# First-attention scores over 128 and 64 channels, the mask joined to the row extreme on VectorE

## The chip, the cores and the metric

The kernel runs on one core of one Trainium2 chip. The metric is the device time of one execution in microseconds, the median of three runs. Names used below: PE is TensorE's matmul, PEld its weight load, DVE VectorE, ACT ScalarE, POOL GpSimd, SP the queue that issues most DMAs.

## The reference

32 images of 128 tokens with 192 channels pass a tokeniser (convolution over 7 tokens, a pointwise matrix, layer norm, relu), then an attention without learned keys, a feed-forward block, a second attention and a second feed-forward block. Only the first attention is changed:

```python
Q = xn[:, None, :, :] * W_qk[None, :, None, :]              # 12 heads, 192 channels
attn = jnp.einsum('bhse,bhte->bhst', Q, Q) / math.sqrt(eb)
attn = jnp.where(causal[None, None], attn, -jnp.inf)
attn = jax.nn.softmax(attn, axis=-1)
out = jnp.einsum('bhst,bhte->bhse', attn, Vv) * N_reg      # Vv = xn - avg_wte
out = out.transpose(0, 2, 1, 3).reshape(xb, sb, H * eb) @ W_o.T
```

So the scores of a head are `xn diag(W_qk^2) xn^T / sqrt(192)`: 192 channels are contracted, for 12 heads of 128 x 128 scores per image.

## The kernel before

Four phases follow each other: `mixing_phase` (tokeniser and first attention, to about 620 us), the first feed-forward with its class experts, the second attention, the second feed-forward. The order of work on each engine is written out by hand, with semaphores between the engines. Only `mixing_phase` changes.

It goes through the images one at a time (`step(k, ...)` on each engine, 32 steps), as a pipeline: in step k image k is scored, image k-1 gets its weighted sum, image k+1 is transposed and scaled, and image k+2 goes through tokeniser and layer norms. Per step:

- **PE** (`step`, after line 630): `scores` of image k; `transpose_probs` of k-1 (12 transposes, L608); `pointwise` of k+2; `transpose_xn` of k+1, which makes `xs` (three transposes, L575) and `xt` (channels by tokens, from a high and a low part of `xn`, L581 and L583); `value_products` of k into the banks of `ring` (five groups, L619 and L620); `attend` of k-1 (L625).
- **scores** (L595, L598): three groups of four heads, each a bank of 512 columns. A group is one matmul that lays the mask (-1e30 above the diagonal) into the bank and two matmuls over 96 channels each. An fp32 matmul is two instructions in the trace, one in fp32r is one.
- **DVE** (`step`, after line 369): adds the attention of k-2 to `h` (L367); three times one convolution instruction (L305; for later images, up to step 25) and one `row_max` (L356, one reduction of a whole group); `take_xs` (L346), layer norm 1 (L310 to L321), `scale_0` (L350: `ys`, that is `xt` times W_qk^2 per head, first 96 channels), layer norm 2 (L327 to L336), `inverse_sum` (L361, L363), `low_part` (L341, the low part of `xn`).
- **ACT**: `exps` of the three groups (L498, per head an ACTIVATE with a row sum, which is followed by a read of the accumulator), `take_probs_t` (L492), `take_xt` (L486), `take_g` (L505), `relu` (L478), `high_part` (L482).
- **POOL**: two pieces of the `wte` sum by accumulating DMA (L241, until step 23), the powers for the layer norms (L245, L249), `scale_1` (L253, `ys` of the other 96 channels) and `normalise` (L258, probabilities times the inverse sum).

A bank of scores is free for image k+1 when `exps` has read it (`exp_ready`). `take_xs` waits for PE's transposes, and `value_products` needs the bank that `take_xs` frees for its third group.

Of the kernel before, what the change touches and what calls it, by code (L numbers as in the profile page):

```python
# [12 lines left out]
DC = D // 2  # L13
# [44 lines left out]
def mixing_phase(nc, io, keep):  # L58
# [3 lines left out]
    with ExitStack() as ctx:  # L62
# [23 lines left out]
        wqk = sb("wqk", [DC, 2, H])  # L86
        nreg = sb("nreg", [L, 1])
        mask = sb("mask", [L, L])
        maskr = sb("maskr", [L, L], F32R)
# [9 lines left out]
        xn = [sb(f"xn{q}", [L, 2 * D], F32R) for q in range(2)]  # L99
        xs = [sb(f"xs{q}", [L, 3, L], F32R) for q in range(2)]  # L100
        xt = [sb(f"xt{q}", [DC, 2, L]) for q in range(2)]
        ys = sb("ys", [DC, 2, H, L])
# [57 lines left out]
        maskr_ready = sem("maskr_ready")  # L160
# [29 lines left out]
        POOL_IMAGES = 16  # L190


# [18 lines left out]
        def _(sp):  # L211
# [9 lines left out]
            sp.dma_start(wqk[:], io["w_qk"].rearrange("(c p) h -> p c h", c=2)).then_inc(first_in, 16)  # L221
# [16 lines left out]
        def _(pool):  # L238
# [12 lines left out]
            def scale_1(k, q):  # L251
                pool.wait_ge(xt_ready, k + 1)
                nc.gpsimd.tensor_tensor(ys[:, 1], xt[q][:, 1, None, :].to_broadcast([DC, H, L]),  # L253
                                        wqk[:, 1, :, None].to_broadcast([DC, H, L]), ALU.mult).then_inc(ys1_ready, 1)
# [39 lines left out]
        def _(dve):  # L294
# [44 lines left out]
            def low_part(k, q):  # L339
                dve.wait_ge(xn_hi, k + 1)  # L340
                nc.vector.scalar_tensor_tensor(xn[q][:, D:2 * D], hc[:, q], rstd2[:, q:q + 1], f32(xn[q][:, 0:D]),  # L341
                                               ALU.mult, ALU.subtract).then_inc(xn_lo, 1)

# [4 lines left out]
            def scale_0(k, q):  # L348
                dve.wait_ge(xt_ready, k + 1)
                nc.vector.tensor_tensor(ys[:, 0], xt[q][:, 0, None, :].to_broadcast([DC, H, L]),  # L350
                                        wqk[:, 0, :, None].to_broadcast([DC, H, L]), ALU.mult).then_inc(ys0_ready, 1)

            def row_max(k, q, j):

                dve.wait_ge(s_ready, 3 * k + j + 1)
                nc.vector.tensor_reduce(nmax[:, q, HG * j:HG * j + HG], s_ps[:, j, :].rearrange("p (h l) -> p h l", l=L),  # L356
                                        AX.X, ALU.max, negate=True).then_inc(nmax_ready, 1)
# [43 lines left out]
            dve.wait_ge(first_in, 16 * 7)  # L401
            nc.vector.tensor_copy(identr[:], ident[:]).then_inc(identr_ready, 1)
            nc.vector.tensor_copy(maskr[:], mask[:]).then_inc(maskr_ready, 1)
            nc.vector.tensor_tensor(wqk[:], wqk[:], wqk[:], ALU.mult).then_inc(wqk_sq, 1)
            dve.wait_ge(wqk_sq, 1)
            nc.vector.tensor_scalar(wqk[:], wqk[:], float(D) ** -0.5, None, ALU.mult).then_inc(wqk_sq, 1)
# [68 lines left out]
        def _(act):  # L475
# [4 lines left out]
            def high_part(k, q):  # L480
                act.wait_ge(hc_ready, k + 1)
                nc.scalar.activation(xn[q][:, 0:D], hc[:, q], ACT.Identity, scale=rstd2[:, q:q + 1]).then_inc(xn_hi, 1)  # L482

            def take_xt(k, q):
                act.wait_ge(xt_in_bank, k + 1)
                nc.scalar.activation(xt[q][:].rearrange("p c l -> p (c l)"), o_ps[0:DC, 0:2 * L],  # L486
                                     ACT.Copy).then_inc(xt_ready, 1)
# [69 lines left out]
        def _(pe):  # L557
# [13 lines left out]
            def transpose_xn(k, q, used, back2):  # L571
                pe.wait_ge(xn_lo, k + 1)
# [7 lines left out]
                for c in range(2):  # L580
                    nc.tensor.matmul(o_ps[0:DC, L * c:L * c + L], xn[q][:, DC * c:DC * c + DC], identr[:],  # L581
                                     start=(c == 0), stop=False, skip_group_check=True)
                    ins = nc.tensor.matmul(o_ps[0:DC, L * c:L * c + L], xn[q][:, D + DC * c:D + DC * c + DC],  # L583
                                           identr[:], start=False, stop=(c == 1), skip_group_check=True)
                ins.then_inc(xt_in_bank, 1)

            def scores(k, q):
                if k == 0:
                    pe.wait_ge(maskr_ready, 1)
# [1134 lines left out]
```

## Time and profile before

| | us |
|---|---|
| runs | 1137.36, 1140.38, 1139.64; median 1139.64 |
| the profiled execution's own time | 1140.29 |
| its span (first to last instruction) | 1138.5 |
| PE / PEld / DVE busy in the span | 1057.2 / 893.7 / 848.1 |
| ACT / POOL busy in the span | 597.2 / 387.7 |

A busy share is a mean over four phases with different limits. PE's busy time is modelled at the end of each matmul, so a busy PE need not be at its peak; where its instructions follow each other without an idle entry, their start-to-start times are what they cost. On DVE an instruction starts somewhat before the one ahead of it ends, so there too start-to-start times are the cost.

### The profile page before, as it was taken

What the parts mean: (1) busy time and instruction counts of PE and PEld (TensorE: products, weight loads), DVE (VectorE), ACT (ScalarE), POOL (GpSimd) and SP (SyncE); (2) the same over time, 40 slices, a digit from 0 to 9 for tenths busy, and PEclk for the clock granted to TensorE, in tenths of its full rate; (3) what the DMA queues carried; (4) which work ended last, traced back from release to release, by engine and by line L of the source; (5) the groups of instructions that cost most, each with busy time, mean ns of one, the idle gap of its engine ahead of it and who ended that gap; (6) DMA issues with size and microseconds to landing.
All of it is one profiled execution on the core that took longest, in us unless ns stands there. A gap on an engine that the chain in (4) does not pass through costs nothing. (4 is left out here: it accounts for less than half of the span.)

```text
span 1138.5 us, 21380 instructions
## 1 busy us (share of the span) xinstructions
PE 1057.2 (93%) x8036; PEld 893.7 (78%) x8036; DVE 848.1 (74%) x1610; ACT 597.2 (52%) x1762; POOL 387.7 (34%) x280
## 2 busy tenths in 40 slices
PE   2799999999999999999995799999699999969998
PEld 1467778778777787777864799989588888869998
DVE  7878778887888878876788899805477777558884
ACT  1564655646546455465552555624256676546554
POOL 2546555555565554543534222200200022011110
PEclk9899999999999999999999799859799999989999
DMA  9953544535445354000000900000200000000001
GB/s 213 221 112 60 108 84 83 111 62 105 89 79 111 70 97 84 1 1 1 1 1 3 236 1 0 0 1 5 64 3 2 3 3 3 2 1 29 28 21 35
DMA packets 25026, 60.73 MB, mean 53 GB/s; under 512 B 3190, under 2 KB 16107, under 8 KB 24556
## 3 DMA queue, kind: packets, MB, share of 16 engines
q0 software_dynamic: 7056, 38.54, 17.6%
q1 hardware_dynamic: 17884, 21.02, 7.6%
q8 instruction: 57, 0.93, 0.3%
q14 instruction: 29, 0.24, 0.1%
HBM read 56.11 MB, written 3.15 MB: 52 GB/s over the span
## 5 line engine op out<-in xcount | busy, mean ns | idle before, releaser
L498 ACT ACTIVATE probs<-s_ps,nmax 128x128 f32<-128x128 f32 x384 | 134.4, 372 | 141.0 <-DVE nmax L356 141.0
L598 PE MATMUL s_ps<-ys,xt 96*128 96x512 f32 x384 | 183.5, 600 | 0.0
L619 PE MATMUL ring<-w,xs 128*128 128x512 f32 (+1 forms) x640 | 165.1, 380 | 1.5 <-ACT probs_t L492 1.5
L619 PEld LDWEIGHTS ring<-w,xs 128*128 128x128 f32 x640 | 115.7, 192 | 25.3 <-ACT probs_t L492 1.7
L625 PE MATMUL o_ps<-g,probs_t 128*128 128x192 f32 x768 | 130.2, 326 | 1.0 <-ACT probs_t L492 1.0
L1076 ACT ACTIVATE gf_f<-hid_ps_f,b 128x256 f32<-128x256 f32 x192 | 79.4, 464 | 94.0 <-PE hid_ps_f L1155 91.0
L1153 PE MATMUL hid_ps_f<-xs_f,w 128*128 128x256 f32 x768 | 122.1, 291 | 6.2 <-DVE xs_f L924 6.2
L598 PEld LDWEIGHTS s_ps<-ys,xt 96*128 96x128 f32 x384 | 73.9, 192 | 67.1 <-issue 63.0
L625 PEld LDWEIGHTS o_ps<-g,probs_t 128*128 128x128 f32 x768 | 124.3, 190 | 1.2 <-issue 1.2
L245 POOL TENSOR_TENSOR rstd<-mv,nhalf 128x1 f32<-128x1 f32 x32 | 61.1, 1910 | 183.4 <-DVE mv L314 183.4
L1153 PEld LDWEIGHTS hid_ps_f<-xs_f,w 128*128 128x128 f32 x768 | 108.6, 197 | 6.8 <-issue 3.7
L258 POOL TENSOR_TENSOR probs<-probs,rinv 128x1536 f32<-128x1536 f32 x32 | 88.1, 2752 | 51.2 <-DVE rinv L363 51.1
L505 ACT ACTIVATE g<-ring 128x512 f32<-128x512 f32 (+1 forms) x160 | 84.9, 551 | 24.5 <-PE ring L620 20.8
L863 POOL TENSOR_TENSOR rstd_f<-mv_f,nhalf 128x2 f32<-128x2 f32 x32 | 29.1, 910 | 193.6 <-DVE mv_f L907 193.6
L253 POOL TENSOR_TENSOR ys<-xt,wqk 96x1536 f32<-96x1536 f32 x32 | 90.9, 2842 | 9.8 <-ACT xt L486 9.8
L341 DVE SCALAR_TENSOR_TENSOR xn<-hc,rstd,xn 128x192 fp32r<-128x192 f32 x32 | 88.6, 2770 | 3.5
L930 DVE TENSOR_TENSOR gl_f<-gf_f,gh_f 128x512 fp32r<-128x512 f32 x96 | 73.7, 792 | 21.0 <-ACT gh_f L1081 18.1
L1449 ACT ACTIVATE probs_t_a<-bank_a 128x384 f32<-128x384 f32 x128 | 55.6, 490 | 62.4 <-PE bank_a L1510 62.3
L498 ACT ACTIVATION_READ_ACCUMULATOR probs<-s_ps,nmax 128x1 f32 x384 | 81.2, 212 | 0.0
L1375 DVE TENSOR_REDUCE nmax_a<-bank_a 128x3 f32<-128x384 f32 x128 | 62.5, 551 | 20.3 <-PE bank_a L1495 20.3
L305 DVE SCALAR_TENSOR_TENSOR conv<-x_pad,taps,conv 96x512 f32<-96x512 f32 (+1 forms) x108 | 73.7, 699 | 4.4 <-ACT conv L512 4.4
L321 DVE SCALAR_TENSOR_TENSOR ypre<-ytmp,rstd,ln_b 128x192 f32<-128x192 f32 x32 | 74.4, 2326 | 1.1
(190 smaller groups left out, 2163.7 us busy)
## 6 DMA issues: line engine op xcount, KB each, us to landing
wte_acc<-in_wte POOLq DMA_DIRECT2D x49, 768.0 KB, 9.7
cls_a<-in_a SPq DMA_DIRECT2D x10, 576.0 KB, 12.7
out<-h SPq DMA_DIRECT2D x16, 192.0 KB, 2.0
x_pad<-in_x SPq DMA_DIRECT2D x2, 1152.0 KB, 26.5
raw<-in_ffn_w SPq DMA_DIRECT2D x4, 384.0 KB, 7.8
g<-in_w_o SPq DMA_DIRECT2D x1, 1152.0 KB, 9.0
g<-in_w_o SPq DMA_DIRECT2D x2, 576.0 KB, 12.3
probs<-in_w_o SPq DMA_DIRECT2D x1, 1152.0 KB, 17.4
```

Source lines behind the costliest of these rows:

```text
L253: nc.gpsimd.tensor_tensor(ys[:, 1], xt[q][:, 1, None, :].to_broadcast([DC, H, L]), wqk[:, 1, :, None].to_broadcast([DC, H, L]), ALU.mult). ...
L258: nc.gpsimd.tensor_tensor(probs[:, q], probs[:, q], rinv[:, q, :, None].to_broadcast([L, H, L]), ALU.mult).then_inc(probs_ready, 1)
L305: nc.vector.scalar_tensor_tensor(dst, x_pad[:, c, first:last, t:t + L], taps[:, c, t:t + 1], dst, ALU.mult, ALU.add).then_inc(conv_step, 1)
L321: nc.vector.scalar_tensor_tensor(ypre[:], ytmp[:], rstd1[:, q:q + 1], ln_b[:], ALU.mult, ALU.add).then_inc(ypre_ready, 1)
L341: nc.vector.scalar_tensor_tensor(xn[q][:, D:2 * D], hc[:, q], rstd2[:, q:q + 1], f32(xn[q][:, 0:D]), ALU.mult, ALU.subtract).then_inc(xn_l ...
L498: ins = nc.scalar.activation(probs[:, q, i, :], s_ps[:, j, L * (i % HG):L * (i % HG) + L], ACT.Exp, bias=nmax[:, q, i:i + 1], accum_out=rs ...
L505: nc.scalar.activation(g[q][:, lo:hi], ring[G_BANK[j]][:, 0:hi - lo], ACT.Copy).then_inc(bank_free[G_BANK[j]], 1)
L598: ins = nc.tensor.matmul(s_ps[:, j, :], xt[q][:, c, :], ys[:, c, HG * j:HG * j + HG, :].rearrange("p h l -> p (h l)"), start=False, stop=( ...
L619: nc.tensor.matmul(ring[b][:, 0:hi - lo], stack[i], w5[:, i, lo:hi], start=(i == 0), stop=False)
L625: ins = nc.tensor.matmul(o_ps[:, 0:D], probs_t[:, j, :], g[q][:, D * j:D * j + D], start=(j == 0), stop=(j == H - 1))
L1076: ins = nc.scalar.activation(gf[:, c, :], hid_ps[i][:, T2 * (c % 2):T2 * (c % 2) + T2], ACT.Gelu, bias=b1[:, c:c + 1])
L1153: nc.tensor.matmul(bank[:, at:at + T2], w1[:, s, cols], xs[q][:, s % 3, :], start=(s == 0), stop=False)
```

## The change

The scores are contracted over 128 and 64 channels. `xn` gets a second copy of its last 64 channels, twice side by side, so that after the transposition they lie on partitions 0 to 63 and again on 64 to 127. The scale of the 128 channels stays on DVE (12 heads), the one of the 64 channels on POOL covers heads 0 to 3 and 8 to 11 on the lower partitions and heads 4 to 7 on the upper ones (8 x 128 columns). The mask matmul and `maskr` go; DVE adds the mask while it finds the row extreme, head by head, and writes the masked scores back to the bank. Scores are negated (the scale has a minus sign, the mask is +1e30, the extreme is a minimum, the exponential has scale -1). ACT takes its work in another order. `w_qk` is loaded by five DMAs in place of one. Left out below: declarations, and the change of a wait from `k + 1` to `2 * k + 2` where `xn_hi` and `xn_lo` are now raised twice per image.

```diff
@@ loads (SP)
-            sp.dma_start(wqk[:], io["w_qk"].rearrange("(c p) h -> p c h", c=2)).then_inc(first_in, 16)
+            sp.dma_start(wqk[:, 0, :], io["w_qk"][0:L]).then_inc(first_in, 16)
+            for at, heads in HALF_HEADS:        # ((0, (0, 8)), (64, (4, 8)))
+                for i, lo in enumerate(heads):
+                    sp.dma_start(wqk[at:at + 64, 1, HG * i:HG * i + HG],
+                                 io["w_qk"][L:D, lo:lo + HG]).then_inc(first_in, 16)
@@ scale_1 (POOL)
-                nc.gpsimd.tensor_tensor(ys[:, 1], xt[q][:, 1, None, :].to_broadcast([DC, H, L]),
-                                        wqk[:, 1, :, None].to_broadcast([DC, H, L]), ALU.mult).then_inc(ys1_ready, 1)
+                nc.gpsimd.tensor_tensor(ys_half[:], xt[q][:, 1, None, :].to_broadcast([L, 2 * HG, L]),
+                                        wqk[:, 1, 0:2 * HG, None].to_broadcast([L, 2 * HG, L]),
+                                        ALU.mult).then_inc(ys1_ready, 1)
@@ low_part (DVE), one more instruction; high_part (ACT) likewise
+                nc.vector.scalar_tensor_tensor(twice(xn[q], 1), hc[:, q, None, L:D].to_broadcast([L, 2, 64]),
+                                               rstd2[:, q:q + 1], f32(twice(xn[q], 0)), ALU.mult,
+                                               ALU.subtract).then_inc(xn_lo, 1)
+                nc.scalar.activation(twice(xn[q], 0), hc[:, q, None, L:D].to_broadcast([L, 2, 64]), ACT.Identity,
+                                     scale=rstd2[:, q:q + 1]).then_inc(xn_hi, 1)
@@ scale_0 (DVE)
-                nc.vector.tensor_tensor(ys[:, 0], xt[q][:, 0, None, :].to_broadcast([DC, H, L]),
-                                        wqk[:, 0, :, None].to_broadcast([DC, H, L]), ALU.mult).then_inc(ys0_ready, 1)
+                nc.vector.tensor_tensor(ys[:], xt[q][:, 0, None, :].to_broadcast([L, H, L]),
+                                        wqk[:, 0, :, None].to_broadcast([L, H, L]), ALU.mult).then_inc(ys0_ready, 1)
@@ row_max (DVE)
-                nc.vector.tensor_reduce(nmax[:, q, HG * j:HG * j + HG], s_ps[:, j, :].rearrange("p (h l) -> p h l", l=L),
-                                        AX.X, ALU.max, negate=True).then_inc(nmax_ready, 1)
+                for i in range(HG):
+                    head = s_ps[:, j, L * i:L * i + L]
+                    ins = nc.vector.tensor_tensor_reduce(head, head, mask[:], 1.0, 3e38, ALU.add, ALU.min,
+                                                         nmax[:, q, HG * j + i:HG * j + i + 1])
+                ins.then_inc(nmax_ready, 1)
@@ set-up (DVE): maskr goes, 11 loads are waited for, the scale of wqk is negated
-            dve.wait_ge(first_in, 16 * 7)
+            dve.wait_ge(first_in, 16 * FIRST_LOADS)
-            nc.vector.tensor_copy(maskr[:], mask[:]).then_inc(maskr_ready, 1)
...
@@ exps, step (ACT)
                     ins = nc.scalar.activation(probs[:, q, i, :], s_ps[:, j, L * (i % HG):L * (i % HG) + L],
-                                               ACT.Exp, bias=nmax[:, q, i:i + 1], accum_out=rsum[:, q, i:i + 1])
+                                               ACT.Exp, bias=nmax[:, q, i:i + 1], scale=-1.0,
+                                               accum_out=rsum[:, q, i:i + 1])
...
-                exps(k, q, 0)
-                exps(k, q, 1)
                 if back1:
                     take_probs_t(k - 1)
+                exps(k, q, 0)
                 if ahead1:
                     take_xt(k + 1, 1 - q)
-                exps(k, q, 2)
+                exps(k, q, 1)
                 for j in range(5):
                     take_g(k, q, j)
+                    if j == 1:
+                        exps(k, q, 2)
@@ transpose_xn (PE): four matmuls as before, 128 columns of weights each
-                    nc.tensor.matmul(o_ps[0:DC, L * c:L * c + L], xn[q][:, DC * c:DC * c + DC], identr[:],
-                                     start=(c == 0), stop=False, skip_group_check=True)
...
+                        at = (D, L)[c] * part + (0, 2 * D)[c]
+                        ins = nc.tensor.matmul(o_ps[:, L * c:L * c + L], xn[q][:, at:at + L], identr[:],
...
@@ scores (PE)
-                    nc.tensor.matmul(s_ps[:, j, :], identr[:], maskr[:, None, :].to_broadcast([L, HG, L]),
-                                     start=True, stop=False)
-                    for c in range(2):
-                        ins = nc.tensor.matmul(s_ps[:, j, :], xt[q][:, c, :],
-                                               ys[:, c, HG * j:HG * j + HG, :].rearrange("p h l -> p (h l)"),
-                                               start=False, stop=(c == 1))
-                    ins.then_inc(s_ready, 1)
+                    nc.tensor.matmul(s_ps[:, j, :], xt[q][:, 0, :],
+                                     ys[:, HG * j:HG * j + HG, :].rearrange("p h l -> p (h l)"), start=True, stop=False)
+                for j, (at, lo) in enumerate(((0, 0), (64, 0), (0, HG))):
+                    nc.tensor.matmul(s_ps[:, j, :], xt[q][at:at + 64, 1, :],
+                                     ys_half[at:at + 64, lo:lo + HG, :].rearrange("p h l -> p (h l)"), start=False,
+                                     stop=True).then_inc(s_ready, 1)
```

## Rows read from the trace of the kernel before

**Rows 1.** Busy time in stretches: stretch, then us (instructions) per engine, clock, DMA.
```profile
200.00:300.00 100.00, 99.98 (x494) 76.54 (x493) 80.24 (x120) 57.08 (x210) 54.86 (x35) 1.00 0.51 95
```

**Rows 2.** Timeline of PEld, one step: start, duration, line, tile, shape, idle before.
```profile
250.72 0.19 PEld L595 LDWEIGHTS s_ps<-maskr,identr 128*128 128x128 f32 x1
...
251.54 0.19 PEld L598 LDWEIGHTS s_ps<-ys,xt 96*128 96x128 f32 x1 [0.24 <-issue]
251.97 0.19 PEld L598 LDWEIGHTS s_ps<-ys,xt 96*128 96x128 f32 x1 [0.24 <-issue]
...
256.30 0.14 PEld L608 LDWEIGHTS ring<-ident,probs 128*128 128x128 f32 x1 [0.24 <-issue]
...
268.37 0.19 PEld L595 LDWEIGHTS s_ps<-maskr,identr 128*128 128x128 f32 x1
```

**Rows 3.** Timeline of DVE, the same step.
```profile
253.54 0.34 DVE L367 TENSOR_TENSOR h<-o_ps,h 128x192 f32<-128x192 f32 x1
253.80 0.73 DVE L305 SCALAR_TENSOR_TENSOR conv<-x_pad,taps,conv 96x512 f32<-96x512 f32 x1
254.46 0.68 DVE L356 TENSOR_REDUCE nmax<-s_ps 128x4 f32<-128x512 f32 x1
255.06 0.73 DVE L305 SCALAR_TENSOR_TENSOR conv<-x_pad,taps,conv 96x512 f32<-96x512 f32 x1
...
259.17 0.56 DVE L346 CAST xs<-ring 128x384 fp32r<-128x384 f32 x1 [1.51 <-PE ring L575]
...
260.30 0.15 DVE L314 TENSOR_SCALAR mv<-mv 128x1 f32<-128x1 f32 x1
260.38 1.75 DVE L350 TENSOR_TENSOR ys<-xt,wqk 96x1536 f32<-96x1536 f32 x1
...
263.03 2.45 DVE L321 SCALAR_TENSOR_TENSOR ypre<-ytmp,rstd,ln_b 128x192 f32<-128x192 f32 x1
...
267.39 0.42 DVE L336 SCALAR_TENSOR_TENSOR hc<-h,mv,ln_w 128x192 f32<-128x192 f32 x1 [0.66 <-POOL rstd L249]
267.73 0.22 DVE L361 RECIPROCAL rinv<-rsum 128x12 f32<-128x12 f32 x1
...
268.33 2.93 DVE L341 SCALAR_TENSOR_TENSOR xn<-hc,rstd,xn 128x192 fp32r<-128x192 f32 x1
```

**Rows 4.** Waits from 100 to 500 us: us in total, times, longest.
```profile
DVE xs L346 <- PE ring L575: 34.6, 23, 1.5
```

**Rows 5.** Timeline of POOL, the same step.
```profile
262.52 2.75 POOL L253 TENSOR_TENSOR ys<-xt,wqk 96x1536 f32<-96x1536 f32 x1
...
268.30 2.75 POOL L258 TENSOR_TENSOR probs<-probs,rinv 128x1536 f32<-128x1536 f32 x1 [0.94 <-DVE rinv L363]
```

**Rows 6.** Timeline of ACT, the same step.
```profile
255.18 0.37 ACT L498 ACTIVATE probs<-s_ps,nmax 128x128 f32<-128x128 f32 x1 [4.52 <-DVE nmax L356]
255.44 0.19 ACT L498 ACTIVATION_READ_ACCUMULATOR probs<-s_ps,nmax 128x1 f32 x1
255.53 0.36 ACT L498 ACTIVATE probs<-s_ps,nmax 128x128 f32<-128x128 f32 x1
...
265.52 0.36 ACT L478 ACTIVATE h<-ypre 128x192 f32<-128x192 f32 x1 [1.86 <-DVE ypre L321]
```

**Rows 7.** Timeline of PEld in the second attention, K of 32 beside K of 128.
```profile
885.07 0.76 PEld L1495 LDWEIGHTS bank_a<-kt_a,qt_a 32*128 32x128 f32 x24 [0.23 <-issue]
885.82 0.79 PEld L1510 LDWEIGHTS bank_a<-qm_a,kt_a 32*128 32x128 f32 x24
...
887.82 0.75 PEld L1545 LDWEIGHTS bank_a<-kt_a,aqk_a 128*128 128x128 f32 x6
888.49 0.36 PEld L1554 LDWEIGHTS bank_a<-ident,o_sb_a 128*128 128x128 f32 x3
```

**Rows 8.** Timeline of SP's queue at the start.
```profile
4.96 0.43 SPq L221 DMA_DIRECT2D wqk<-in_w_qk  x1
```

**Rows 9.** Timeline of DVE in the tail of the phase.
```profile
591.42 0.69 DVE L356 TENSOR_REDUCE nmax<-s_ps 128x4 f32<-128x512 f32 x1 [0.64 <-PE s_ps L598]
```

More of the change, by code:

```diff
@@ L85, in mixing_phase @@
         ln_w = sb("ln_w", [L, D])
-        wqk = sb("wqk", [DC, 2, H])
+        wqk = sb("wqk", [L, 2, H])
         nreg = sb("nreg", [L, 1])
         mask = sb("mask", [L, L])
-        maskr = sb("maskr", [L, L], F32R)
         conv = [sb(f"conv{g}", [DC + 1, 2, QUAD, L]) for g in range(2)]
@@ L98, in mixing_phase @@
         hc = sb("hc", [L, 2, D])
-        xn = [sb(f"xn{q}", [L, 2 * D], F32R) for q in range(2)]
+        xn = [sb(f"xn{q}", [L, 2 * D + 2 * L], F32R) for q in range(2)]
         xs = [sb(f"xs{q}", [L, 3, L], F32R) for q in range(2)]
-        xt = [sb(f"xt{q}", [DC, 2, L]) for q in range(2)]
-        ys = sb("ys", [DC, 2, H, L])
+        xt = [sb(f"xt{q}", [L, 2, L]) for q in range(2)]
+        ys = sb("ys", [L, H, L])
+        ys_half = sb("ys_half", [L, 2 * HG, L])
         nmax = sb("nmax", [L, 2, H])
@@ L159, in mixing_phase @@
         s_ready = sem("s_ready")
-        maskr_ready = sem("maskr_ready")
         nmax_ready = sem("nmax_ready")
@@ L190, in mixing_phase, with twice @@
         POOL_IMAGES = 16
+        HALF_HEADS = ((0, (0, 2 * HG)), (64, (HG, 2 * HG)))
+        FIRST_LOADS = 11
+        def twice(x, part):
+            return x[:, 2 * D + L * part:2 * D + L * part + L].rearrange("p (a d) -> p a d", a=2)
         def conv_done(k):
@@ L339, in low_part @@
             def low_part(k, q):
-                dve.wait_ge(xn_hi, k + 1)
+                dve.wait_ge(xn_hi, 2 * k + 2)
                 nc.vector.scalar_tensor_tensor(xn[q][:, D:2 * D], hc[:, q], rstd2[:, q:q + 1], f32(xn[q][:, 0:D]),
                                                ALU.mult, ALU.subtract).then_inc(xn_lo, 1)
+                nc.vector.scalar_tensor_tensor(twice(xn[q], 1), hc[:, q, None, L:D].to_broadcast([L, 2, 64]),
+                                               rstd2[:, q:q + 1], f32(twice(xn[q], 0)), ALU.mult,
+                                               ALU.subtract).then_inc(xn_lo, 1)
             def take_xs(k, q):
@@ L400, in _ @@
             convolve(0, 0, TAP_STEPS)
-            dve.wait_ge(first_in, 16 * 7)
+            dve.wait_ge(first_in, 16 * FIRST_LOADS)
             nc.vector.tensor_copy(identr[:], ident[:]).then_inc(identr_ready, 1)
-            nc.vector.tensor_copy(maskr[:], mask[:]).then_inc(maskr_ready, 1)
-            nc.vector.tensor_tensor(wqk[:], wqk[:], wqk[:], ALU.mult).then_inc(wqk_sq, 1)
+            w_used = wqk[:].rearrange("p c h -> p (c h)")[:, 0:H + 2 * HG]
+            nc.vector.tensor_tensor(w_used, w_used, w_used, ALU.mult).then_inc(wqk_sq, 1)
             dve.wait_ge(wqk_sq, 1)
-            nc.vector.tensor_scalar(wqk[:], wqk[:], float(D) ** -0.5, None, ALU.mult).then_inc(wqk_sq, 1)
+            nc.vector.tensor_scalar(w_used, w_used, -float(D) ** -0.5, None, ALU.mult).then_inc(wqk_sq, 1)
             nc.vector.tensor_scalar(nneg[:], nreg[:], -1.0, None, ALU.mult).then_inc(nneg_ready, 1)
@@ L482, in high_part @@
                 nc.scalar.activation(xn[q][:, 0:D], hc[:, q], ACT.Identity, scale=rstd2[:, q:q + 1]).then_inc(xn_hi, 1)
+                nc.scalar.activation(twice(xn[q], 0), hc[:, q, None, L:D].to_broadcast([L, 2, 64]), ACT.Identity,
+                                     scale=rstd2[:, q:q + 1]).then_inc(xn_hi, 1)
             def take_xt(k, q):
                 act.wait_ge(xt_in_bank, k + 1)
-                nc.scalar.activation(xt[q][:].rearrange("p c l -> p (c l)"), o_ps[0:DC, 0:2 * L],
+                nc.scalar.activation(xt[q][:].rearrange("p c l -> p (c l)"), o_ps[:, 0:2 * L],
                                      ACT.Copy).then_inc(xt_ready, 1)
@@ L571, in transpose_xn @@
             def transpose_xn(k, q, used, back2):
-                pe.wait_ge(xn_lo, k + 1)
+                pe.wait_ge(xn_lo, 2 * k + 2)
                 wait_bank(0, used)
@@ L580, in transpose_xn @@
                 for c in range(2):
-                    nc.tensor.matmul(o_ps[0:DC, L * c:L * c + L], xn[q][:, DC * c:DC * c + DC], identr[:],
-                                     start=(c == 0), stop=False, skip_group_check=True)
-                    ins = nc.tensor.matmul(o_ps[0:DC, L * c:L * c + L], xn[q][:, D + DC * c:D + DC * c + DC],
-                                           identr[:], start=False, stop=(c == 1), skip_group_check=True)
+                    for part in range(2):
+                        at = (D, L)[c] * part + (0, 2 * D)[c]
+                        ins = nc.tensor.matmul(o_ps[:, L * c:L * c + L], xn[q][:, at:at + L], identr[:],
+                                               start=(c == 0 and part == 0), stop=(c == 1 and part == 1),
+                                               skip_group_check=True)
                 ins.then_inc(xt_in_bank, 1)
             def scores(k, q):
-                if k == 0:
-                    pe.wait_ge(maskr_ready, 1)
                 pe.wait_ge(ys0_ready, k + 1)
@@ L1710 @@
         "ident": np.eye(L, dtype=np.float32),
-        "mask": np.triu(np.full((L, L), -1e30, np.float32), 1),
+        "mask": np.triu(np.full((L, L), 1e30, np.float32), 1),
         "nreg": (1.0 / np.arange(1, L + 1, dtype=np.float32))[:, None].astype(np.float32),
```

## The prediction

> **What bounds the kernel now.** The change touches only the phase that runs to about 620 us, so I looked first at the busy time in stretches: PE is busy 99.98 of 100 us at full clock, while DVE is busy 80 and ACT 57 [rows 1]. Then the timeline of one step, engine by engine. PEld starts image k's scores at 250.72 and those of the next image at 268.37, so a step takes 17.65 us, and between them PE waits for no other engine; the scores themselves take from 250.72 to 256.30, which is 5.58 us [rows 2]. DVE's row shows how much room there is: in each step it waits once for PE, 1.51 us before it takes the transposed `xn` [rows 3], and so it does in all 23 steps between 100 and 500 us [rows 4]. Its other idle times (0.66 us and the like) are waits in its own chain with POOL and ACT and stay with it. So PE sets the step at 17.65 us, and DVE's chain alone would need 17.65 - 1.51 = 16.14 us: the cover over any work added to DVE is 1.51 us per step. The question is how much PE gives back and how much DVE takes.
>
> **PE.** A group of scores was a mask matmul and four instructions of 0.43 us (two fp32 matmuls, 251.54 to 251.97) [rows 2]. After, 128 channels cost 3 x 2 x 0.43 = 2.58 us. The 64 channels are again six instructions of 512 columns, but groups 0 and 1 lie on different partitions. Whether two such matmuls run beside each other the phase does not show; the second attention does, with 32 rows: 24 instructions of 128 columns start within 0.75 us (31 ns each), where full-height ones of the same width need (888.49 - 887.82) / 6 = 0.11 us [rows 7]. With three groups on two halves only one pair can overlap, so four slots in place of six: 1.72 us; without overlap it is 2.58. I take 1.72, as the nearest row overlaps. For the change of tile height I add 0.2 us, a little under the 0.23 us that PEld stood idle ahead of the 32-row burst [rows 7]. PE's step: 17.65 - 5.58 + 2.58 + 1.72 + 0.20 = 16.57 us; without overlap 17.43.
>
> The Trainium skill ("TensorEngine Tiling (Array Packing)", "Key Properties") says that changing the tiling mode drains TensorE, which the new scores do twice in every step. The trace agrees that it costs something, at most those 0.23 us, and by that rule nothing in the sum would change.
>
> **DVE, the row extreme.** Three reductions of 512 columns go, each 0.60 us from start to start (254.46 to 255.06) [rows 3]: -1.80 us. Twelve additions with a running minimum over 128 columns come. No row shows this operation, nor DVE writing a PSUM bank. From below: an addition of 192 columns out of PSUM costs 0.26 us (253.54 to 253.80) and the reduction 0.60 for 512, so a column costs (0.60 - 0.26) / 320 = 1.06 ns, and 128 columns without anything more 0.26 - 64 x 0.00106 = 0.19 us. From above: if the row result is a second instruction, as on ACT, where each exponential is followed by a read of the accumulator [rows 6], and nothing overlaps, it is the addition's whole duration, 0.34 - 0.07 = 0.27, and the 0.15 of a one-column instruction, 0.42 us [rows 3]. In between: 0.19 plus the 0.08 from start to start of a one-column instruction (260.30 to 260.38) [rows 3] is 0.27; ACT's pair of 128 columns costs 0.35 (255.18 to 255.53) [rows 6]. I take 0.30, near DVE's own rows and with a little of what the pair costs on ACT: 12 x 0.30 = 3.60 us.
>
> The Trainium skill ("VectorE: DVE Perf Modes", "Two Vector instructions with no wait between them") says that an op which also writes out its accumulator is two instructions; no run here shows it on DVE. Its page "Vector Engine (DVE) Microarchitecture Reference", "Measured stream behaviour on trn2", gives 1.0417 ns per column and about 75 ns per instruction; by that the pair would be an estimated 0.28 us, and the time below about 6 us shorter.
>
> **DVE, the rest.** The second `low_part` instruction comes after the first, which waits for POOL anyway: it ends at 268.33 + 2.93 = 271.26, 0.21 after POOL's `normalise` (268.30 + 2.75) [rows 3, 5]. So nothing hides it. The nearest row is L336, 192 columns with a per-row scalar, 0.34 us from start to start [rows 3]; less 64 columns, +0.27. The second `high_part` on ACT ends while POOL still runs: nothing. `scale_0` has 1536 columns as before: nothing. `scale_1` has 1024 in place of 1536: 2.75 x 2/3 = 1.83 us on POOL. DVE's `ypre` (L321) lasts 2.45 us only because it ends 0.21 after it (265.48 against 265.27) [rows 3, 5]: -0.92 us for DVE. ACT, which has to rectify `ypre` next, waits 1.86 us for it [rows 6] and does no more work than before, so its new order can follow; if it could not, part of the 0.92 would come back.
>
> DVE's step: 16.14 - 1.80 + 3.60 + 0.27 - 0.92 = 17.29 us, in general 13.69 + 12 t with t the cost of one masked minimum.
>
> **Sum.** With t = 0.30 DVE is the later engine: 17.29 against 16.57, and a step gains 0.36 us. What is late next is `take_xs`: PE will wait for the bank before its third group of value products, some 0.7 us per step. The convolution is in steps up to 25; leaving out 0 and 1, that is 24 x -0.36 = -8.6. In steps 26 to 29 DVE lacks three convolution instructions of 0.66 [rows 3], 15.31 us, and PE sets the step: 4 x (16.57 - 17.65) = -4.3. In the tail DVE sets the end; the row extremes of the last image cost 1.8 more there, less the 0.64 that it waited for PE [rows 9]: +1.2. At the start SP issues four more loads, 0.43 each [rows 8], ahead of the mask and the large loads: up to +1.7, against a shorter `scale_1` in the same chain, -0.9, and steps 0 and 1 lose the mask matmuls too: I take 0 for all of it, with 1.5 either way. Sum -11.7. The profiled execution took 1140.29, of which the span is 1138.5, and is 0.65 above the median: 1128.6 on its scale, 1128 on the median's.
>
> **How t carries it.** Each 0.01 us of t is 24 x 0.12 = 2.9 us. At 0.27 the time is 1119, at 0.33 a step costs what it did and 1137 is left from the late steps. At 0.24 or less PE is the bound.
>
> **Rivals.**
> A: DVE never becomes the bound (t at most 0.25, close to the bare 0.19). Then 28 x -1.08 = -30 and the tail +0.5: 1110. For it: immediates only, one input from SBUF, no wait between the twelve. Against: ACT's row shows that a row result is not free.
> B, on the other side: the twelve minima are slower than 0.34, because the result is read only once the addition has left the pipeline, or because each reads and writes the same PSUM bank. It decides from t = 0.34. At 0.35 a step costs 17.89, +0.24 x 24 = +5.8, with -4.3 and +1.8: 1143. At 0.42: 18.73, +26, -4 (steps 26 to 29 at 16.75), +2.6: 1164. For it: ACT's 0.35, and that no row shows DVE writing PSUM. Against: DVE's small instructions follow each other within 0.08.
> C: the halves of 64 channels do not overlap. PE's step is then 17.43, just above DVE's: 28 x -0.22 + 1.2 = -5, 1134, whatever t is below 0.31. Against: the 32-row burst.
>
> **Chances.** The forecast (t from 0.26 to 0.34, 1116 to 1139) 0.47, A 0.13, C 0.10, B 0.30. The range 1109 to 1160 holds A and B up to t = 0.40 and leaves out some 0.2; the forecast's own range is 1116 to 1139. A difference of under 0.3% (3.4 us) can't be told from none here. Faster: 0.42 of the forecast, A, and most of C, 0.63. Same: the rest of the forecast and of C and the lower end of B, 0.14. Slower: 0.23.
>
> **What would show it.** The masked minimum's start-to-start time on DVE, and whether an accumulator read stands behind each. DVE's 1.51 us wait before L346 gone, an idle entry on PE before the third group of value products, a step near 17.3 us that falls to about 16.6 once the convolutions end. The six 64-channel instructions within 1.7 to 1.9 us, two of them starting together. `ypre` at about 1.5 us in place of 2.45. The forecast is wrong if DVE's step is not the sum above, above all if t is not between 0.26 and 0.34.

## The result, and the profile after

| | before | after |
|---|---|---|
| median of four runs | 1138.81 us (1137.36 to 1140.38) | 1107.74 us (1106.77 to 1108.56) |
| ratio | | 0.9727 [0.9709, 0.9744] |
| span of the profiled execution | 1138.5 us | 1105.0 us |
| second layer's first statistic (end of the phase) | 622.08 us | 589.28 us |
| one step, images 2 to 25 | 17.65 us | 16.54 us |
| one step, images 26 to 29 | 17.59 us | 16.48 us |

The kernel became 31 us faster, 20 us more than predicted, and a little more than rival A gave (1110). A step is measured here from the first transpose of `probs` of one image to that of the next.

Busy time in the same stretch (stretch, us and instructions per engine, clock, DMA): PE is still always busy at a granted clock of 1.00, and DVE now works 86 of 100 us in place of 80 [rows 1].

```profile
200.00:300.00 100.00, 100.00 (x512) 75.95 (x511) 86.00 (x260) 59.23 (x223) 54.04 (x38) 1.00 0.51 97
```

PEld, one step (start, duration, line, shape, idle before), to be read against [rows 2]. The 128-channel matmuls follow each other at 0.43 us. The 64-channel ones start at 256.71, four of them within 0.30 us of loading: the first two groups run beside each other. The weights of the third are loaded at 257.25 and 257.68. The idle 0.76 us stand at the two changes of tile height. Scores start at 253.88 and end at 258.62.

```profile
253.88 0.35 PEld L614 LDWEIGHTS s_ps<-ys,xt 128*128 128x128 f32 x2
...
255.33 0.19 PEld L614 LDWEIGHTS s_ps<-ys,xt 128*128 128x128 f32 x1 [0.24 <-issue]
255.76 0.19 PEld L614 LDWEIGHTS s_ps<-ys,xt 128*128 128x128 f32 x1 [0.24 <-issue]
256.71 0.30 PEld L617 LDWEIGHTS s_ps<-ys_half,xt 64*128 64x128 f32 x4 [0.76 <-issue]
257.25 0.19 PEld L617 LDWEIGHTS s_ps<-ys_half,xt 64*128 64x128 f32 x1 [0.23 <-issue]
257.68 0.19 PEld L617 LDWEIGHTS s_ps<-ys_half,xt 64*128 64x128 f32 x1 [0.24 <-issue]
258.62 1.29 PEld L626 LDWEIGHTS ring<-ident,probs 128*128 128x128 f32 x12 [0.76 <-issue]
259.88 0.30 PEld L583 LDWEIGHTS y_ps<-pw,conv 97*128 97x128 f32 x2
...
263.66 0.77 PEld L637 LDWEIGHTS ring<-w,xs 128*128 128x128 f32 x4 [0.23 <-DVE xs L359]
```

DVE, the same step, against [rows 3]. Each masked minimum has a second record, the read of its accumulator, but that record starts together with the next minimum. A group therefore takes 259.82 - 258.86 = 0.96 us, 0.21 for the first and 0.25 for each other. No idle time stands ahead of L359 any more; before, it was 1.51 us.

```profile
258.20 0.73 DVE L315 SCALAR_TENSOR_TENSOR conv<-x_pad,taps,conv 96x512 f32<-96x512 f32 x1
258.86 0.28 DVE L371 CUSTOM_DVE_ANT_0 s_ps<-s_ps,mask 128x128 f32<-128x128 f32 x1
259.07 0.13 DVE L371 DVE_READ_ACCUMULATOR2_ANT nmax<- 128x1 f32 x1
259.07 0.32 DVE L371 CUSTOM_DVE_ANT_0 s_ps<-s_ps,mask 128x128 f32<-128x128 f32 x1
259.32 0.13 DVE L371 DVE_READ_ACCUMULATOR2_ANT nmax<- 128x1 f32 x1
259.32 0.32 DVE L371 CUSTOM_DVE_ANT_0 s_ps<-s_ps,mask 128x128 f32<-128x128 f32 x1
...
259.82 0.74 DVE L315 SCALAR_TENSOR_TENSOR conv<-x_pad,taps,conv 96x512 f32<-96x512 f32 x1
...
263.06 0.55 DVE L359 CAST xs<-ring 128x384 fp32r<-128x384 f32 x1
...
264.26 1.75 DVE L363 TENSOR_TENSOR ys<-xt,wqk 128x1536 f32<-128x1536 f32 x1
...
266.91 1.59 DVE L331 SCALAR_TENSOR_TENSOR ypre<-ytmp,rstd,ln_b 128x192 f32<-128x192 f32 x1
```

The waits from 100 to 500 us (us in total, times, longest), against [rows 4]: DVE waits for PE once in all, and PE's weight load now waits for DVE, 5.4 / 22 = 0.25 us per step, at `xs`. Most of this is covered: the step is only 0.06 us longer than the 16.48 us without convolution.

```profile
PEld ring L637 <- DVE xs L359: 5.4, 22, 0.4
DVE s_ps L371 <- PE s_ps L617: 1.4, 1, 1.4
```

Of the span's 33.5 us, the 28 steps from image 2 to 29 gave 30.9 (494.1 to 463.2), the start 3.0 (the step from image 0 to 1 fell from 21.76 to 17.30, and the first transpose came 1.5 later), the step of image 30 0.8, and the rest of the kernel 0.7; the last step took 1.9 more. The medians differ by 31.1 and not by 33.5, because the execution profiled before was 1.5 us above its median and the one after 1.0 below.

### The profile page after: what moved, and what is told of

Read it like the earlier page. It is cut to its first block and busy times, and to the rows that moved or that the text cites. A ratio compares the mean times of both kernels' runs of the same rounds, so it can differ in the third digit from the quotient of the medians.

```text
span 1105.0 us, 21927 instructions
## 1 busy us (share of the span) xinstructions
PE 1022.8 (93%) x7940; PEld 859.7 (78%) x7940; DVE 851.2 (77%) x2313; ACT 595.9 (54%) x1794; POOL 359.5 (33%) x280
## 5 line engine op out<-in xcount | busy, mean ns | idle before, releaser
L516 ACT ACTIVATE probs<-s_ps,nmax 128x128 f32<-128x128 f32 x384 | 140.7, 430 | 7.9 <-DVE nmax L371 7.9
L637 PEld LDWEIGHTS ring<-w,xs 128*128 128x128 f32 x640 | 112.5, 190 | 29.4 <-DVE xs L359 7.3
L643 PE MATMUL o_ps<-g,probs_t 128*128 128x192 f32 x768 | 133.6, 332 | 0.9 <-ACT probs_t L510 0.9
L510 ACT ACTIVATE probs_t<-ring 128x512 f32<-128x512 f32 x96 | 50.6, 598 | 147.3 <-PE ring L626 147.3
L254 POOL TENSOR_TENSOR rstd<-mv,nhalf 128x1 f32<-128x1 f32 x32 | 55.4, 1732 | 174.8 <-DVE mv L324 174.8
L516 ACT ACTIVATION_READ_ACCUMULATOR probs<-s_ps,nmax 128x1 f32 x384 | 104.2, 271 | 0.0
L371 DVE CUSTOM_DVE_ANT_0 s_ps<-s_ps,mask 128x128 f32<-128x128 f32 x384 | 98.6, 316 | 5.5 <-PE s_ps L617 5.5
L614 PE MATMUL s_ps<-ys,xt 128*128 128x512 f32 x192 | 90.0, 606 | 4.3 <-POOL ys_half L262 2.7
L351 DVE SCALAR_TENSOR_TENSOR xn<-hc,rstd,xn 128x192 fp32r<-128x192 f32 x32 | 79.9, 2496 | 12.3 <-ACT xn L499 12.3
L1185 PE MATMUL out_ps_f<-w,gh_f 128*128 128x384 f32 x384 | 72.2, 336 | 3.0 <-DVE h L957 3.0
```

The source lines that it names most:

```text
L371: ins = nc.vector.tensor_tensor_reduce(head, head, mask[:], 1.0, 3e38, ALU.add, ALU.min, nmax[:, q, HG * j + i:HG * j + i + 1])
L614: nc.tensor.matmul(s_ps[:, j, :], xt[q][:, 0, :], ys[:, HG * j:HG * j + HG, :].rearrange("p h l -> p (h l)"), start=True, stop=False)
L637: nc.tensor.matmul(ring[b][:, 0:hi - lo], stack[i], w5[:, i, lo:hi], start=(i == 0), stop=False)
L643: ins = nc.tensor.matmul(o_ps[:, 0:D], probs_t[:, j, :], g[q][:, D * j:D * j + D], start=(j == 0), stop=(j == H - 1))
L1185: nc.tensor.matmul(out_ps[:, i, 0:2 * D], gh[q][:, c, t], w2[:, c].rearrange("f s d -> f (s d)"), start=(c == 0), stop=False, skip_group_c ...
```

## The experiments

The theory after the result: DVE's chain is 13.69 + 12 t as predicted, with t = 0.24 in place of 0.30, so DVE (16.57 by the sum) and PE (16.48) tie, and either one bounds the step if anything is added to it. The rivals: PE alone bounds it and DVE has room; or the gain comes from one part alone, the mask, the split or ACT's new order. The kernel before was timed again beside each set, with medians of 1137.5 to 1139.0. In the diffs, names like `mask_4` and `ys_group(j)` stand for longer slices, and `MINIMA` for the four masked minima of a group.

**One part at a time.** First the split into 128 and 64 channels, with ACT's new order, but with the mask again a matmul and the row extreme again a reduction.

```diff
-                    nc.tensor.matmul(s_ps[:, j, :], xt[q][:, 0, :], ys_group(j), start=True, stop=False)
+                    nc.tensor.matmul(s_ps[:, j, :], identr[:], maskr_4, start=True, stop=False)
+                    nc.tensor.matmul(s_ps[:, j, :], xt[q][:, 0, :], ys_group(j), start=False, stop=False)
...
-                MINIMA
+                nc.vector.tensor_reduce(nmax_group(j), s_ps_group(j), AX.X, ALU.min)
```

> The changed kernel with the mask again laid by a PE matmul in fp32r and the row extreme again one reduction per group; the split into 128 and 64 channels, the shorter POOL scale and ACT's new order stay. Theory (a step costs the later of two chains, PE 16.5 us and DVE 16.5 us after the change): PE gets three mask matmuls back, 3 x 0.235 = 0.7, so 17.2 us; DVE falls to 16.54 - 2.88 + 1.80 = 15.5 and waits for PE again. Step 17.2, time about 1125. Rival (the gain comes from taking the mask off PE, the split gives nothing): about 1138. Rival (the gain is the split alone): about 1108.

Measured: 1122.13 us (1120.04 to 1124.25), ratio 0.9859 [0.9843, 0.9876]; a step takes 17.18 us, with or without convolution. DVE waits for PE again, now for the scores:

```profile
DVE nmax L371 <- PE s_ps L621: 33.5, 23, 2.1
```

Then the masked minimum alone: the kernel before, with its two halves of 96 channels, but the mask added on DVE and ACT's new order.

```diff
-                    nc.tensor.matmul(s_ps[:, j, :], identr[:], maskr_4, start=True, stop=False)
...
-                nc.vector.tensor_reduce(nmax_group(j), s_ps_group(j), AX.X, ALU.max, negate=True)
+                MINIMA
```

> The kernel before, with the mask joined to the row extreme on DVE and ACT's new order, but scores over 96 and 96 channels and the POOL scale of 1536 columns as before. Theory: PE 17.65 - 0.70 = 16.95, DVE 16.14 - 1.80 + 12 x 0.24 = 17.2, so DVE sets the step at 17.2 while the convolutions last and PE at 16.95 after: about 1127. Rival (PE sets the step throughout): 16.95, about 1119. Rival (the join gives nothing without the split): 1138.

Measured: 1121.41 us (1115.81 to 1122.91), ratio 0.9835 [0.9803, 0.9867]; a step takes 17.13 us with convolution and 16.89 without. The first is DVE's: by the prediction's terms, without the shorter `ypre` and the second `low_part`, 16.14 - 1.80 + 12 x 0.24 = 17.22. PE waits for DVE at `xs` here too. The time is some 6 us under its theory's 1127, most of it from the first step, 16.90 us in place of 21.76, which the theory had not counted.

So each of the two kernels is some 17 us faster. Both hold ACT's new order, which alone gives 3.7 (below): the split and the mask are worth 13 to 14 each, and the three add up to 30 of the 31 measured. They add up because each relieves the engine that the other leaves as the bound. The split shortens PE's scores and, through POOL's smaller scale, DVE's `ypre`; the joined mask shortens PE and lengthens DVE. With the mask alone DVE holds the step at 17.13; less the 0.86 of `ypre` and with the 0.26 of the second `low_part` that is 16.53, and the kernel after has 16.54.

**ACT's order.** The kernel after with ACT's old order (and, below, the new order alone in the kernel before).

```diff
-                if back1:
-                    take_probs_t(k - 1)
                 exps(k, q, 0)
+                exps(k, q, 1)
+                if back1:
+                    take_probs_t(k - 1)
                 if ahead1:
                     take_xt(k + 1, 1 - q)
-                exps(k, q, 1)
+                exps(k, q, 2)
                 for j in range(5):
                     take_g(k, q, j)
-                    if j == 1:
-                        exps(k, q, 2)
```

> The changed kernel with ACT's old order: both first groups of exponentials ahead of the copies of the transposed probabilities. My prediction priced the new order at nothing. If that holds: 1108. Rival (the new order carries the gain): the first row extreme is ready 6.1 us after the scores begin, eight exponentials of 0.344 follow, and only then the copies that free the bank for PE's transposes of the next image, so PE waits some 2 us per step and DVE's take_xs comes later by as much: a step of about 18.4, 1160, slower than the kernel before.

Measured: 1210.77 us (1207.48 to 1211.64), ratio 1.0622 [1.0601, 1.0643], slower than the kernel before. Steps take 20.2 us (one in five to seven 18.6). PE's timeline shows where: before L594 it stands still for ring bank 0, which ACT has not emptied, and the matmuls behind the wait run slower for some 3 us (L636 needs 2.02 us for four, 1.10 later in the step).

```profile
264.45 1.53 PE L625 MATMUL ring<-ident,probs 128*128 128x128 f32 x12
...
268.59 0.42 PE L594 MATMUL ring<-identr,xn 128*128 128x128 f32 x3 [1.95 <-ACT probs_t L510]
...
269.61 2.02 PE L636 MATMUL ring<-w,xs 128*128 128x512 f32 x4
...
273.26 1.10 PE L636 MATMUL ring<-w,xs 128*128 128x512 f32 x4
```

ACT's timeline shows why: the first exponential starts only at 264.83, since all first passes of PE now stand ahead of the first finished group, and `take_probs_t` is behind eight exponentials, at 267.83, while the transposes that it takes were issued from 264.45. Before the change it started at 257.93, when the last of them had been issued.

```profile
264.83 0.37 ACT L516 ACTIVATE probs<-s_ps,nmax 128x128 f32<-128x128 f32 x1 [5.85 <-DVE nmax L371]
...
267.83 1.58 ACT L510 ACTIVATE probs_t<-ring 128x512 f32<-128x512 f32 x3
```

The busy time shows the clock (last columns: clock, DMA share, GB/s): PE is 90% busy and the granted clock 0.93 in this stretch, where it was 1.00 in both kernels. Below it stand two steps that follow each other, a short one and a long one.

```profile
200.00:300.00 100.00, 90.23 (x426) 68.19 (x425) 73.07 (x216) 50.88 (x182) 45.04 (x31) 0.93 0.42 79
245.81:264.45 18.64, 16.69 (x85) 12.56 (x85) 14.49 (x46) 9.80 (x36) 8.89 (x6) 1.00 0.40 72
264.45:284.66 20.21, 18.26 (x85) 13.83 (x84) 14.51 (x46) 10.02 (x36) 8.91 (x6) 0.92 0.47 89
```

PE stands still for the same 1.95 us in both. The granted clock is 1.00 in the short step and 0.92, as a mean, in the long one. So of the 3.7 us that a long step costs, 2.1 are the wait (18.64 against 16.54) and 1.6 are the clock. Why the clock falls behind this wait in most steps and not in all is not shown. The rival's mechanism holds, and its step of 18.4 is close to that of the steps at full clock; its price was too low because it left the clock out.

The new order alone, put into the kernel before:

> The kernel before with ACT's new order alone: take_probs_t ahead of the exponentials, take_xt after their first group, the third group among the take_g. Scores, mask and row extreme stay as before. Theory (the order pays only because the new scores are shorter; before, PE waited for nothing that ACT does): PE still sets the step at 17.65 us, time 1138 give or take 3. Rival (the order is a gain of its own, since PE's row hid waits): a step nearer 17.2, 1126. Rival on the other side (the third group of exponentials, now late, holds the row extreme's bank and the inverse sums): a step of 18 us or more, over 1146.

Measured: 1135.31 us (1133.5 to 1136.13), ratio 0.9964 [0.995, 0.9978]. Steps take 17.59 us, PE's own length. What it gains is above all the first step, 17.35 us in place of 21.76: 4.4 us, as much as that step lost in the kernel after. The order is worth little by itself, and the new scores cannot do without it.

**Is DVE at the bound?** One reduction of 512 columns more per step on DVE, its result unused.

```diff
+                if j == 0:
+                    nc.vector.tensor_reduce(spare[:], mask_4, AX.X, ALU.min)
                 dve.wait_ge(s_ready, 3 * k + j + 1)
```

> The changed kernel with one more DVE instruction per step, a reduction of 512 columns of the mask from SBUF into a spare tile (some 0.60 us from start to start), ahead of the first row extreme. Theory (DVE's chain is at the bound in the 24 steps with convolutions, and waits for PE in the later ones): +0.55 to +0.60 x 24 = 13 to 14 us, 1121. Rival (PE sets the step, DVE has room): less than 2 us, 1109.

Measured: 1122.84 us (1122.68 to 1124.5), ratio 0.9864 [0.9847, 0.988]. Steps with convolution grew by 0.59 us to 17.13, the others stayed at 16.47. DVE has no room while it convolves and room afterwards; the rival with PE alone falls.

**What a masked minimum is made of.** Three kernels, each with one edit of the kernel after. The plain addition leaves the row extreme out; the second writes the sum to SBUF; the third takes one minimum over a whole bank, so that four heads of a row share an extreme.

```diff
-   nc.vector.tensor_tensor_reduce(head, head, mask[:], 1.0, 3e38, ALU.add, ALU.min, nmax_of_head)
+   nc.vector.tensor_tensor(head, head, mask[:], ALU.add)                                 # plain addition
+   nc.vector.tensor_tensor_reduce(probs[:, q, HG * j + i, :], head, mask[:], ...)        # sum to SBUF
+   nc.vector.tensor_tensor_reduce(bank, bank, mask_4, ..., nmax[:, q, j:j + 1])          # one for 512 columns
```

> The kernel after with twelve plain additions of the mask in place of the masked minima: no row result is written, the exponentials use a constant in place of the row extreme. This prices the row result by itself. Theory (the row result costs what the masked minimum takes over the 0.19 us worked out for a bare addition of 128 columns): additions 0.19 us from start to start against 0.25, DVE 0.7 us per step less, PE sets the step at 16.48, 1104 to 1107. Rival (the row result is free, and 0.12 us is what any DVE instruction of this shape costs besides its columns): 0.25 from start to start, 1108.

> The kernel after, but the masked minimum writes its sum to SBUF (into probs, where the exponentials then work in place) and not back into the PSUM bank that it reads. Theory (reading and writing one PSUM bank costs DVE nothing): still 0.25 us from start to start, DVE's step unchanged, 1106 to 1110. Rival (the common bank costs something): nearer 0.2 us, DVE 0.6 less per step, PE sets it, 1105. Rival (a write to SBUF costs more than one to PSUM, or meets POOL's transfers): 0.3 us or more, a DVE step of 17.1, 1122.

> The kernel after with one masked minimum over each bank's 512 columns in place of four over 128 (the extreme is then shared by four heads of a row). DVE's work for a group falls from 0.96 us to an estimated 0.6 to 0.7 (the 512-column reduction of the kernel before took 0.60), some 0.9 us per step. Theory (PE and DVE are tied: DVE needs 16.54 us in the steps with convolutions and PE 16.48 by itself): the gain stops at PE, 24 x 0.06 = 1.4 us and up to 0.9 in the tail, 1105 to 1107. Rival (PE's 16.48 still holds waits for DVE): each step falls by up to 0.9, 1083 to 1100. Rival (one operation over 512 columns is no cheaper than four over 128): 1108.

Measured, with the mean time from the start of a group to the start of what follows it:

| | group of four heads | us per head | time, us | ratio to before |
|---|---|---|---|---|
| after | 0.96 | 0.24 | 1107.74 | 0.9727 [0.9709, 0.9744] |
| plain addition, in PSUM | 0.80 | 0.20 | 1104.65 | 0.9703 [0.9685, 0.9721] |
| masked minimum, sum to SBUF | 0.84 | 0.21 | 1105.19 | 0.9712 [0.9697, 0.9727] |
| one masked minimum of 512 | 0.62 | 0.16 | 1103.77 | 0.9679 [0.9661, 0.9698] |

DVE's timeline of the plain addition, then of the sum to SBUF, then of the single minimum, each with the instruction that follows:

```profile
260.44 0.88 DVE L371 TENSOR_TENSOR s_ps<-s_ps,mask 128x128 f32<-128x128 f32 x4
261.23 0.74 DVE L315 SCALAR_TENSOR_TENSOR conv<-x_pad,taps,conv 96x512 f32<-96x512 f32 x1
```

```profile
259.21 0.28 DVE L371 CUSTOM_DVE_ANT_0 probs<-s_ps,mask 128x128 f32<-128x128 f32 x1
259.42 0.08 DVE L371 DVE_READ_ACCUMULATOR2_ANT nmax<- 128x1 f32 x1
259.42 0.28 DVE L371 CUSTOM_DVE_ANT_0 probs<-s_ps,mask 128x128 f32<-128x128 f32 x1
...
260.05 0.74 DVE L315 SCALAR_TENSOR_TENSOR conv<-x_pad,taps,conv 96x512 f32<-96x512 f32 x1
```

```profile
259.08 0.70 DVE L370 CUSTOM_DVE_ANT_1 s_ps<-s_ps,mask 128x512 f32<-128x512 f32 x1 [0.71 <-PE s_ps L615]
259.70 0.14 DVE L370 DVE_READ_ACCUMULATOR2_ANT nmax<- 128x1 f32 x1
259.70 0.74 DVE L315 SCALAR_TENSOR_TENSOR conv<-x_pad,taps,conv 96x512 f32<-96x512 f32 x1
```

A row result adds 0.04 us per head to a bare addition in PSUM. With its sum in SBUF the minimum is only 0.01 above that addition, and the accumulator's read lasts 0.08 us in place of 0.13; an addition alone into SBUF was not tried, so the 0.01 is not the row result's own price. The joined operation over 512 columns costs what the reduction did before (0.62 against 0.60): one operation in place of four saves 0.34 us per group. The theory on the common bank was wrong by that 0.03 us, and its rival right. In all three kernels a step then takes 16.47 to 16.48 us, which is PE's own: two to four us are all that DVE's relief gave here.

**The pair and the changes of height.** The 64-channel matmuls at full height: no two run beside each other, and the height never changes.

```diff
-                    nc.tensor.matmul(s_ps[:, j, :], xt[q][at:at + 64, 1, :], ys_half[at:at + 64, ...], ...)
+                    nc.tensor.matmul(s_ps[:, j, :], xt[q][:, 1, :], ys_half[:, ...], ...)
```

> The kernel after, but the 64-channel matmuls run on all 128 rows, in one tile height: no pair runs beside each other and the height never changes (each group then also takes in the other half's heads, so the scores are not the reference's). Theory (the pair saves two slots of 0.43 us and the two changes of height cost some 0.1 to 0.3 us each): PE's step goes from 16.48 to between 16.9 and 17.2, PE bound, time 1119 to 1128. Rival (the changes of height cost as much as the pair saves): 1108, no change. Rival (the changes are free): 17.34, 1131.

Measured: 1120.64 us (1119.7 to 1122.17), ratio 0.9833 [0.9817, 0.9849]; a step takes 16.99 us. PE's timeline from the first scores to the end of the transposes of `probs`, first in the kernel after, then at full height, where it is 0.51 us longer (6.46 against 5.95):

```profile
254.04 2.74 PE L614 MATMUL s_ps<-ys,xt 128*128 128x512 f32 x6
256.71 1.98 PE L617 MATMUL s_ps<-ys_half,xt 64*128 64x512 f32 x6
258.62 1.53 PE L626 MATMUL ring<-ident,probs 128*128 128x128 f32 x12
259.99 0.33 PE L583 MATMUL y_ps<-pw,conv 97*128 97x192 f32 x1
```

```profile
260.92 2.74 PE L614 MATMUL s_ps<-ys,xt 128*128 128x512 f32 x6
263.49 2.74 PE L617 MATMUL s_ps<-ys_half,xt 128*128 128x512 f32 x6
266.07 1.47 PE L626 MATMUL ring<-ident,probs 128*128 128x128 f32 x12
267.38 0.33 PE L583 MATMUL y_ps<-pw,conv 97*128 97x192 f32 x1
```

The pair takes away two slots, 0.86 us, and 0.51 of them arrive: the two changes of height cost 0.35 us per step together. From start to start the rows show where: 0.10 on the six full-height matmuls (2.67 against 2.57), 0.19 on the 64-channel ones (1.91, where four slots are 1.72) and 0.06 on the transposes (1.37 against 1.31). The Trainium skill ("TensorEngine Tiling (Array Packing)", "Key Properties") says that a change of tiling mode drains TensorE. The trace agrees: at each of the two changes 0.76 us pass without a weight load, and together they cost this 0.35 us.

**Versions that go further.** The kernel after leaves one group of scores without a partner. Here each half of the partitions holds six heads (256 and 512 columns, and 512 and 256); the third bank's two parts wait for one another, so that the halves don't write it at once.

```diff
-        HALF_HEADS = ((0, (0, 2 * HG)), (64, (HG, 2 * HG)))
+        HALF_HEADS = ((0, ((0, 2 * HG, 2), (2, HG, HG))), (64, ((0, 0, HG), (HG, 2 * HG + 2, 2))))
...
-                for j, (at, lo) in enumerate(((0, 0), (64, 0), (0, HG))):
+                for j, at, i, n, col in ((2, 0, 0, 2, 0), (0, 64, 0, HG, 0), (1, 0, 2, HG, 0), (2, 64, HG, 2, 2 * L)):
...
+                    if j == 1:
+                        pe.wait_ge(first_half, k + 1)
```

> The kernel after, but the 64 channels are shared evenly: each half of the partitions holds six heads, so that both row tiles work all the time (256 and 512 columns, then 512 and 256) and POOL scales 768 columns in place of 1024. Theory (PE and DVE tie, and this relieves both): PE's 64-channel part falls from 4 to 3 slots of 0.43, a step of PE to 16.05; ypre on DVE falls by the 0.46 us that POOL's scale is shorter, a step of DVE to 16.08; 28 steps of 0.43 less: 1095. Rival (the row tiles don't overlap beyond the one pair, or the wait between the two parts of the third bank costs what they save): PE stays at 16.48, only the 0.06 of the tie goes: 1106. Rival (ypre does not follow POOL): DVE stays at 16.54, 24 steps unchanged and 4 lose 0.43: 1106.

Measured: 1096.12 us (1092.55 to 1096.94), ratio 0.9614 [0.9596, 0.9632]; a step takes 16.11 us with convolution, 16.05 without, both within 0.03 of the theory. All eight 64-channel instructions are loaded within 1.16 us:

```profile
253.72 1.16 PEld L618 LDWEIGHTS s_ps<-ys_half,xt 64*128 64x128 f32 x8 [0.76 <-issue]
255.22 1.29 PEld L630 LDWEIGHTS ring<-ident,probs 128*128 128x128 f32 x12 [0.33 <-issue]
```

DVE bounds it again by a little, so the two cheaper row extremes were joined to it, first the shared one, then the sum to SBUF.

> The 64 channels shared evenly over the two halves, and one masked minimum per bank of 512 columns (an extreme shared by four heads of a row). Theory (with even halves PE's own step is 16.05 us, as in the last convolution-free steps of that kernel, and DVE's 16.11; the joint minimum takes another 1.0 us off DVE): PE alone sets the step, 28 x 0.05 = 1.5 us under the even halves' 1096.1: 1093 to 1095. Rival (DVE's relief lets its large scale_0 start beside POOL's, which lengthens POOL's and holds ypre, as the joint minimum alone showed, 3.1 us against 1.9): no gain, 1096. Rival (PE's 16.05 still holds waits for DVE): 1085 or less.

> The 64 channels shared evenly over the two halves, and the masked minimum writes its sum to SBUF in place of PSUM, with an extreme for each head as in the kernel after. Theory (DVE's step was 16.11 us with even halves, and a group of four minima costs 0.85 in place of 0.96 with the sum in SBUF, 0.33 us per step less; PE alone needs 16.05): PE sets every step, as with the joint minimum, 1089 to 1093. Rival (the two reliefs share a cover, since POOL's scale and ypre move with DVE): DVE still sets the step at 16.1, 1096.

Measured: 1089.55 us (1088.9 to 1091.05), ratio 0.9574 [0.9561, 0.9587], and 1091.35 us (1090.62 to 1095.31), ratio 0.9589 [0.9569, 0.9608]; steps of 16.05 and 16.06 us, PE's own. The first came out 3.5 us under its theory, and its step did not: its span is 6.6 us shorter than with even halves alone, of which the phase gave 4.9 (573.73 against 578.63): some 2 in the steps, 2 up to and in the first step, 1 in the last. The theory had counted the steps alone; the other 1.7 us are outside the phase and unexplained. The rival about POOL's scale rested on a misreading: the 3.1 us scale of the single-minimum kernel stands behind a `rstd` of 0.56 us, the 1.9 us one behind a `rstd` of 2.00, and the sum is about the same. The second keeps an extreme for each head and is the fastest version that computes the row extremes as the kernel after does.

## Why the prediction was wrong, step by step

- **t, the masked minimum: the step that failed.** "I take 0.30"; it is 0.24, a quarter of a group's 0.96 us. Both ends held: 0.24 lies between 0.19 and 0.42, and the bare addition, worked out as 0.19, is 0.20. What failed is the choice between them. The prediction added the 0.08 us of a one-column instruction for the row result, and leant towards ACT's pair (0.35). The second record exists, but it starts together with the next minimum, and costs 0.04 us. The Trainium skill's figures ("Vector Engine (DVE) Microarchitecture Reference", "Measured stream behaviour on trn2"), by which the prediction had an estimated 0.28, are also above it.
- **DVE's sum, 13.69 + 12 t: right.** At 12 t = 3 x 0.96 it gives 16.57 us; the step is 16.54. `ypre` fell from 2.45 to 1.59 (-0.86, forecast -0.92). The second `low_part` takes 0.26 us, as forecast (257.67 to 257.93).
- **PE's step, 16.57: 16.48 measured without convolution, the mechanism right, the closeness in part luck.** The pair overlaps as read off the 32-row burst [rows 7], and rival C falls. But errors of the sum cancel. The three mask matmuls are worth 0.70 us (17.18 with the split alone, against 16.48), and the sum gave them 5.58 - 12 x 0.43 = 0.42. The two changes of height cost 0.35 in place of 0.20. The transposes of `xn`, four of them wider by a third, take 0.11 more (PEld, without convolution: 508.80 to 509.58 against 540.80 to 541.47), and the sum had nothing for them. And PE's own step before was 17.59, as the new order alone shows, and not 17.65.
- **The sum.** With t = 0.24 the prediction's own text has PE as the bound, its rival A: 1110. The last 2 us are the start. "I take 0 for all of it, with 1.5 either way": the start gave 3.0. The first step lost 4.5, and the new order alone takes 4.4 off it: this is ACT's, and the prediction had no term for it. Against that, the first transposes come 1.5 later. SP issues the last of the `w_o` loads 2.6 us later, behind its four new ones (11.77 against 9.15), and ACT, which needs them, starts 1.0 later (29.37 against 28.38, after 1.17 us of waiting for that DMA). With the split alone, which has the same loads, ACT starts at 28.11, so this part varies from run to run.
- **"Its new order can follow": priced as if it were free either way.** It costs nothing, as said, but the prediction never asked what the old order would do with the new scores. That is 103 us (1210.77 against 1107.74). It would have been a rival of the other sign.
- **What is late next: right in place.** PE's weight load waits for `take_xs`, 0.25 us per step and not 0.7, and 0.06 of it lengthens the step, again by the size of t. In steps 26 to 29 PE is the bound, as forecast. In the last one DVE sets the end, as forecast: the row extremes take 2.93 us (556.40 to 559.33) where they took 2.51 with the wait (589.51 to 592.02), 0.4 more in place of 1.2.

The chances were set by t: A had 0.13, with bounds of 0.19 and 0.42 and a row (ACT's) from another engine pulling the value up. The lower end of the range, 1109, rested on A's 1110, which had nothing for the start. Each 0.01 us of t was 2.9 us of time, so the 0.06 made 17 of the 20 us.

## What to carry to other kernels

Where one small operation is repeated twelve times in a step, its price decides the forecast: take a spread from the same engine's rows, and don't let another engine's pair move it. Where two engines are near a tie, price every edit on both; two parts add up here only because each relieves the engine at which the other would stop, and a third edit that both hold must be timed alone before their gains are compared. When the moment at which a first result appears moves, look at every in-order queue behind it: an order that "does no more work" can be what keeps the change from losing.

## What was not expected of the hardware

- DVE's accumulator read does not take a place of its own in the stream: start to start, a masked minimum of 128 columns is 0.25 us with its sum in PSUM (0.21 for the first of four), 0.21 with its sum in SBUF, and an addition without a row result 0.20.
- With a wait of PE of 1.95 us in each step the granted clock was 0.93 in 100 us stretches with PE 90% busy, and four matmuls behind the wait took 2.02 us in place of 1.10 (L636). The lower clock cost 1.6 us in most steps; in one of five to seven, with the same wait, the granted clock stayed at 1.00.
- A change of tile height and back cost 0.35 us, about 40% of what the overlapping pair saved.
